# Wv and A loaded from ACT's queue, and every fourth chunk of W1 held in h's buffer

**Trace summary.** One profiled execution on the slowest core, in us unless ns is written; L12 is line 12 of the kernel. 1 busy time (PEld: TensorE's weight loads), 2 busy tenths in 40 slices (PEclk: granted clock), 3 DMA queues, 4 the chain that ended last, 5 costly groups with the idle time before them and its releaser, 6 DMA issues.

```text
span 2387.9 us, 28475 instructions; the slowest of 8 cores (2376.9 to 2387.9 us)
## 1 busy us (share of the span) xinstructions
PE 2278.0 (95%) x10868; PEld 1047.8 (44%) x10868; DVE 717.5 (30%) x1178; ACT 426.1 (18%) x761; POOL 162.7 (7%) x76
## 2 busy tenths in 40 slices
PE   0879999999999999999999999999999999999999
PEld 0334444444444444444444444444444444444444
DVE  1763412134131431323313251314413233121420
ACT  5862211012020220202202020101202022010210
POOL 0030200011000110000100020001100011000000
PEclk9989999999999999999999999999999999999999
DMA  9958412143022330332203241214203223021010
GB/s 314 283 142 183 124 49 54 62 115 89 18 80 70 98 80 9 89 96 64 80 10 89 74 126 48 62 54 132 80 9 89 77 83 89 13 76 71 10 54 36
DMA packets 139620, 201.76 MB, mean 84 GB/s; under 512 B 106016, under 2 KB 106144, under 8 KB 130848
## 3 DMA queue, kind: packets, MB, share of 16 engines
q1 hardware_dynamic: 138384, 193.49, 27.8%
q0 software_dynamic: 528, 6.29, 1.7%
q10 hardware_dynamic: 576, 0.15, 0.0%
HBM read 157.96 MB, written 25.17 MB: 77 GB/s over the span
## 4 chain that ended last, share of the span: by engine, by line
PE 89%; DMA 5%; SPq 2%; DVE 2%; issue 1%; ACT 1%; DVEq 0%; ACTq 0%
PE pA L498 35%; PE pY L541 17%; PE pA L541 17%; PE pA L575 5%; PE pY L588 5%; PE pY L620 3%; PE pA L620 2%; DMA big<-wv_d 2%; DMA big<-w2t 2%; DMA big<-w1t 1%; PE pA L527 1%; PE pA L460 1%; PE pA L561 1%; SPq L314 1%; PE pT L601 1%
## 5 line engine op out<-in xcount | busy, mean ns | idle before, releaser
L498 PE MATMUL pA<-xa,w1s 128*128 128x512 bf16 x2048 | 446.4, 381 | 5.6 <-ACT w1s L912 5.6
L498 PE MATMUL pA<-big,w1s 128*128 128x512 bf16 x2016 | 436.4, 379 | 0.0
L541 PE MATMUL pY<-big,hb 128*128 128x512 fp8e4 x1920 | 419.3, 379 | 0.0
L541 PE MATMUL pA<-big,hb 128*128 128x512 fp8e4 x1920 | 419.3, 379 | 0.0
L917 ACT ACTIVATE hb<-pA,b_sb 128x512 bf16<-128x512 f32 x240 | 165.0, 688 | 1107.8 <-PE pA L498 1102.7
L735 DVE TENSOR_SCALAR hb<-pA,b_sb 128x512 bf16<-128x512 f32 x240 | 180.2, 751 | 516.9 <-PE pA L498 512.4
L498 PEld LDWEIGHTS pA<-xa,w1s 128*128 128x128 fp8e4 x2048 | 201.0, 98 | 249.2 <-issue 10.2
L498 PEld LDWEIGHTS pA<-big,w1s 128*128 128x128 fp8e4 x2016 | 197.2, 98 | 237.6
L541 PEld LDWEIGHTS pA<-big,hb 128*128 128x128 bf16 x1920 | 187.9, 98 | 226.5
L541 PEld LDWEIGHTS pY<-big,hb 128*128 128x128 bf16 x1920 | 187.8, 98 | 226.6
L1020 POOL TENSOR_TENSOR big<-big,b2h 128x1024 f32<-128x1024 f32 x32 | 75.1, 2345 | 1135.8 <-DVE xm L677 1135.8
(11 more groups left out here) (69 smaller groups left out, 1147.2 us busy)
## 6 DMA issues: line engine op xcount, KB each, us to landing
w1s<-w1q SPq DMA_DIRECT2D x120, 512.0 KB, 3.2
big<-w2t SPq DMA_DIRECT2D x16, 1024.0 KB, 12.1
big<-wv_d SPq DMA_DIRECT2D x16, 1024.0 KB, 6.1
big<-a_d SPq DMA_DIRECT2D x14, 1024.0 KB, 4.9
big<-w1t SPq DMA_DIRECT2D x12, 1024.0 KB, 27.3
x<-x SPq DMA_DIRECT2D x16, 512.0 KB, 4.5
big<-x SPq DMA_DIRECT2D x16, 512.0 KB, 4.3
out<-x SPq DMA_DIRECT2D x16, 512.0 KB, 2.9
```

Source lines behind the costliest of these rows:

```text
L498: m = e.matmul(pA[b][:], w1s[:, n % 3, ci, (fc % 4) * 128:(fc % 4 + 1) * 128], xin(ci), start=(ci == 0), stop=(ci == DC - 1))
L541: m = e.matmul(ps[b][:], h_(fc, i * 128, (i + 1) * 128), W2_(fc, dh * 512, (dh + 1) * 512), start=(fc == 0), stop=(fc == FC - 1))
```

**Old kernel.**

- time, median of 3 runs (lowest to highest): 2392.84 us (2388.6 to 2575.79)
- time of the profiled execution: 2389.48 us
- its span on the slowest core, core 5 (all cores): 2387.9 us (2376.9 to 2387.9)
- PE busy: 2278.0 us, 95%
- DVE, ACT, POOL busy: 717.5, 426.1, 162.7 us
- transfers from wv_d (half of Wv), x16: 1024 KB, median 6.1 us from issue to landing
- transfers from a_d (half of A), x14: 1024 KB, median 4.9 us from issue to landing
- transfers from w2t, x16: 1024 KB, median 12.1 us from issue to landing

**Computes.**

```python
def quantize(W):                      # ternary weights
    gamma = mean(abs(W))
    return clip(round(W / (gamma + 1e-5)), -1, 1)

def ffn(x):                           # W1: 4096 x 1024, W2: 1024 x 4096
    return relu(x @ quantize(W1).T + b1) @ quantize(W2).T + b2

def attention(x):                     # one head, causal, d = 1024
    q, k, v = x @ wq, x @ wk, x @ wv
    s = where(causal, q @ k.T / 32, -inf)
    return softmax(s) @ v

x = x + 0.5 * ffn(layernorm(x))       # x: 16 x 2048 x 1024, f32
x = x + attention(layernorm(x))
x = x + 0.5 * ffn(layernorm(x))
```

**Modification.** Two things change. The loads of the halves of Wv and A move from SP's program to ACT's, at the same steps of the attention; the load of A now stands behind ACT's copy of the fourth (eighth) value block. And h's buffer holds W1's chunks 0, 4, 8 and 12 in place of 0 to 3, so that W2's loads 4 to 15 follow W1's chunks 1, 2, 3, 5, 6, 7, 9, 10, 11, 13, 14 and 15, in place of 4 to 15.

```diff
+W1_SLOT = {j: j // 4 * 3 + j % 4 - 1 for j in range(16) if j % 4}
...
     def w_slot(mat, j):
-        if mat == 0 and j < 4:
-            return hb_f[:, j * 2048:(j + 1) * 2048]
-        return slot(SLOT[j])
+        if mat == 0 and j % 4 == 0:
+            return hb_f[:, j // 4 * 2048:(j // 4 + 1) * 2048]
+        return slot(SLOT[j] if mat == 1 else W1_SLOT[j])
...
 # sync_prog
             for k in range(4):
                 load_w2(k, SLOT[k])
-            for k in range(16):
-                e.wait_ge(s_q, k + 1)
-                if k >= 4:
+            k = 4
+            for j in range(16):
+                e.wait_ge(s_q, j + 1)
+                if j % 4:
                     load_w2(k, SLOT[k])
-                if k % 2 == 1:
-                    fs = k // 2
+                    k += 1
+                if j % 2 == 1:
+                    fs = j // 2
                     e.dma_start(out=w1q[fs], in_=w1s[:, fs % 3]).then_inc(dS1[fs % 3], 16)
...
                 if kind == "Q":
-                    b, u = A.take()
-                    if n % 4 == 3:
-                        if c == 0:
-                            e.wait_ge(dGV, 32)
-                            e.wait_ge(dSA[n // 4], 16)
-                        e.wait_ge(fullA[b], u)
-                        load_av(wv_d, n // 4)
+                    A.take()
                 elif kind == "V":
-                    b, u = Y.take()
-                    if n % 4 == 3 and c + 1 < NU:
-                        e.wait_ge(fullY[b], u)
-                        load_av(a_d, n // 4)
+                    Y.take()
...
 # scalar_prog
+        def load_av(src, h):
+            e.dma_start(out=big_bf[:, AV0 + h * 4096:AV0 + (h + 1) * 4096],
+                        in_=src[h].rearrange("p c d -> p (c d)")).then_inc(dAV[h], 16)
...
                 if kind == "Q":
-                    A.skip(1)
+                    b, u = A.take()
+                    if n % 4 == 3:
+                        if c == 0:
+                            e.wait_ge(dGV, 32)
+                            e.wait_ge(dSA[n // 4], 16)
+                        e.wait_ge(fullA[b], u)
+                        load_av(wv_d, n // 4)
                 elif kind == "V":
                     values(n)
+                    if n % 4 == 3 and c + 1 < NU:
+                        load_av(a_d, n // 4)
```

More of the change, by code:

```diff
@@ L110, in w_slot @@
     def w_slot(mat, j):
-        if mat == 0 and j < 4:
-            return hb_f[:, j * 2048:(j + 1) * 2048]
-        return slot(SLOT[j])
+        if mat == 0 and j % 4 == 0:
+            return hb_f[:, j // 4 * 2048:(j // 4 + 1) * 2048]
+        return slot(SLOT[j] if mat == 1 else W1_SLOT[j])
     def w_sem(mat, j):
-        if mat == 0 and j < 4:
-            return dF[17 + j], 16
-        return dF[SLOT[j]], 32 if mat == 1 and j >= 4 else 16
+        if mat == 0 and j % 4 == 0:
+            return dF[17 + j // 4], 16
+        if mat == 0:
+            return dF[W1_SLOT[j]], 16
+        return dF[SLOT[j]], 32 if j >= 4 else 16
     V0, K0, AV0, XB0, X1 = 0, 4 * 4096, 8 * 4096, 10 * 4096, 11 * 2048
@@ L303, in load_w2 @@
             e.dma_start(out=slot(s), in_=w2t[k]).then_inc(dF[s], 16)
-        def load_av(src, h):
-            e.dma_start(out=big_bf[:, AV0 + h * 4096:AV0 + (h + 1) * 4096],
-                        in_=src[h].rearrange("p c d -> p (c d)")).then_inc(dAV[h], 16)
         def start():
```

**Estimate beforehand.** The prediction took PE to bound the kernel, busy 2278.0 of 2387.9 us. From 2392.84 us it subtracted 1.1 us for W2's loads and 11 us for the waits for Wv, giving 2381 us, range 2371 to 2390.

**Outcome.** Change in run time: -0.39%.

| | before | after |
|---|---|---|
| time, median (21 runs each) | 2393.27 us | 2384.08 us |
| ratio, with its 95% interval | | 0.9961 [0.9947, 0.9976] |
| span of the slowest core (of all cores), profiled execution | 2387.9 us (2376.9 to 2387.9) | 2382.4 us (2366.3 to 2382.4) |
| mean span of the eight cores | 2382.8 us | 2375.3 us |

The account below looks back on a forecast made before the run.

Parts of the forecast that it names:

- PE bounds the kernel: Whole kernel: PE is busy 2278.0 of 2387.9 us, so the change can only shorten what PE waits for.
- The wait for W2's sum: Start-up, PE's one 13.1 us wait for the sum of W2's last chunk: hardly moves, since transfers are already saturated.
- 1.1 us to be had: W2's loads, 105 to 136 us: only the DMA engines' idle share can be saved, 1.1 us.
- W1's stores: W1's fp8 stores fall behind more loads, perhaps holding up a few quantizations; PE has 13.1 us of slack for it.
- The wait for Wv: First value product, seven of eight attentions: 14.5 us of waits; load starts 1.9 us sooner from ACT, 11 us saved.
- the forecast of 12 us for the whole: Whole kernel: about 12 us saved, from 1.1 us at W2's loads and 11 us at the waits for Wv.
- ACT, in order: Strongest way to the other side: 30 issues delay ACT's exponentials and value copies, 1 us of PE each, giving 2411 us.

**Why the prediction was right, and what it mis-sized.**

The main cause of the 9 us is the moment at which the first half of Wv is issued in seven of the eight attentions. On SP the load stood behind a transpose, which had to wait for DVE's normalization and then be issued; so it went out 2.1 us after the fourth query product had freed its place, in the mean. On ACT it goes out after 0.2 us. The load must land before the first value product, which stands four query products (6.9 us) behind; it took 6.2 us to land before and 6.9 us after, in the mean, so with the delay PE waited 1.6 us in each of the seven attentions, and without it 0.6 us (a load that lands early gives nothing back for one that lands late). The eight attentions together went from 488.2 to 480.8 us in the mean of the eight cores. That this is the cause, and not the second queue, was shown by leaving all loads on SP and putting those of Wv ahead of the transposes in SP's program: 2385.84 us, 0.9966 [0.9953, 0.9979] of the kernel before, and the same 480.8 us in the attentions as with the change. With the loads moved to ACT and W1's chunks left in their places the kernel took 2384.61 us (0.9971 [0.9961, 0.9981]). With ACT's load of the first half put behind the fifth query product, where it went out 3.4 us after the fourth, the gain turned into a loss: 2404.55 us (1.0055 [1.0039, 1.0070]).

The Trainium skill says the same of the second queue (DMA: Bandwidth & Descriptors, section "Issuing engines are not separate DMA queues"): DMAs from different issuing engines end up on the same DMA engines, and issuing from several at once saves only the time on the sequencer. The runs agree: the second queue made no load shorter (median 6.1 us before, 6.9 us after on the slowest cores). The Trainium skill's section calls that saving usually small beside the transfer. Here it was 1.9 us beside 6 to 7 us, for the most part the issue of the transpose that stood ahead of the load in SP's program (1.60 us in the first attention), and it decided a wait.

Point by point:

- *PE bounds the kernel, and the change can only shorten what it waits for.* Right in the main: the feed-forward passes between the attentions and the work behind the last one took the same time within 0.1 us. But in the attentions PE's own busy time fell too, from 473.6 to 472.0 us in the mean of the cores, because in the kernel before some matmuls behind waits for Wv ran at half the clock (the last section shows it).
- *The wait for W2's sum hardly moves, because the transfers are saturated; 1.1 us to be had.* Right in the main. The new place of W1's chunks lets some of W2's loads issue sooner, though not the last two (on the slowest cores from 123.18 us, before from 121.31). The DMA engines were 98% and 93% busy after as they were 98% and 94% before (slowest cores), and the last chunk landed at 134.3 us against 134.6 in the mean of the cores. The wait itself fell from 13.1 to 11.7 us there, but mostly because PE came to it 1.1 us later. With that part of the change alone the kernel took 2392.70 us, 0.9989 [0.9971, 1.0007] of before. The 1.1 us themselves are neither shown nor excluded: the preparation of the weights, up to the product Wq Wk^T, ended at 199.64 us in the mean of the cores, against 199.75, and over the six kernels that were run the three with W1's new place lie 1.0 us lower, with the cores of one kernel scattered over 3 to 6 us.
- *W1's stores fall behind more loads and hold up some quantizations, which the slack covers.* Right: on the slowest core one such store took 21.92 us to land, against 15.2 at the most before, PE's gaps inside the first product grew from 1.16 us to 2.20, and it then waited 11.4 us for the sum in place of 13.1.
- *The wait for Wv: the load would start 1.9 us sooner, and 11 of 14.5 us would be saved.* The mechanism and the 1.9 us are right (2.1 us to 0.2 us in the mean). The saving is the term that was mis-sized. First, 14.5 us was the core with the longest waits; the mean of the eight was 11.05. Second, the sum took the median landing of 6.1 us as unchanged and as if every load took it, so that the 7 us of query products would cover it. Issued sooner, the seven loads took 6.9 us in the mean, and single ones 5.3 to 9.3, so 4.5 us of waits were left. Not the queue made them longer: issued as early from SP they took 6.8 us. In the last attention, which has no transposes, the load took 5.0 us; that the transposes lengthen it in the others is likely, but was not tested by itself. Saved were 6.5 us of waits in the mean. About 0.8 us of it came back where the first scores now wait for DVE's copies of the queries, and 1.6 us more were saved by the clock, which the forecast did not have; so the attentions became 7.4 us shorter, and the medians of the time fell by 9.2 us (the ratio's interval allows 5.7 to 12.7). That the forecast of 12 us for the whole came nearer to the 9.2 than its own term did to 6.5 is luck in part.
- *ACT, in order, might hold up its other work by 1 us for each of the 30 issues.* It did not: an issue took 0.33 us on ACT, and the attentions became no longer than with the load on SP ahead of the transposes (480.8 us both). What ACT's order can cost showed only where the load was put behind ACT's work for a LayerNorm: the load went out 3.4 us after the fourth query product in place of 1.9.

**What to carry to other kernels.**

Where a DMA refills a buffer just in time, look in the timeline at the gap between the moment when the buffer comes free and the moment of issue, and at what the issuing engine does in it. Moving the DMA to an engine that is idle then, or putting it ahead of the other work in the same engine's program, gave the same here (2384.61 us and 2385.84 us); the second needs no new queue. Issuing loads earlier into transfers that are already saturated moved little here: with the DMA engines 98% and 93% busy the last chunk of W2 landed 0.3 us sooner. And work out such a saving from the spread of the landing times, with the load at its new moment, rather than from their median at the old one: 6.1 us was expected to fit under 6.9 us of work, and 4.5 of 11.05 us of waits were left.

**What the runs showed of the hardware.**

A wait of PE can cost more than its length. On core 5 of the kernel before, the first attention (length, busy time of PE, PEld, DVE, ACT, POOL, granted clock, DMA share, GB/s) shows the clock before the wait for Wv, in it, right behind it and later:

```profile
228.00:241.00 13.00, 13.00 (x62) 5.85 (x60) 10.75 (x21) 2.09 (x7) 4.37 (x2) 1.00 0.68 211
241.80:245.40 3.60, 0.02 (x1) 0.00 (x0) 1.04 (x2) 0.00 (x0) 2.34 (x1) 0.79 1.09 277
245.50:250.70 5.20, 5.20 (x22) 2.70 (x23) 1.26 (x3) 0.59 (x1) 2.34 (x1) 0.50 0.69 193
254.50:263.00 8.50, 8.50 (x42) 3.88 (x40) 0.85 (x2) 3.01 (x6) 0.00 (x0) 1.00 0.25 84
```

The granted clock was 1.00 in the query products, 0.79 in the 3.6 us of waiting, 0.50 in the 5.2 us behind it, which is 1.2 of 2.4 GHz, and 1.00 later. The eight matmuls behind the wait took 3.57 us; behind a shorter wait, as on core 2 of the same execution (1.04 us), they took 1.89. So that wait of 3.62 us cost 1.7 us more in those eight matmuls, and about 2.6 us, half of the 5.2, until the clock was back. This happened in some attentions only.

It is why the attentions changed by more than the waits. Half of the time that PE was busy at a granted clock of 0.50 is an estimate of what the lower clock cost. Summed over the eight attentions it is 1.5 us in the mean of the cores before, 0.0 in the changed kernel, and 6.1 us where the load was issued behind the fifth query product; PE's busy time in the attentions is 473.6, 472.0 and 478.2 us. Less that estimate, the busy time is between 471.9 and 472.1 us in all six kernels that were run. So of the 7.4 us that the change saved in the attentions 1.6 are the clock's, and so are 6.2 of the 20.8 us by which the later load lengthened them. The Trainium skill (TensorE: Matmul & The Clock Gate, section "What's actually happening") tells of an array that drops to 1.2 GHz when it has been idle; the rows above agree.
